# Clearing a stage's semaphores inside the following stage, on Pool, in a four-stage decoder kernel

## What was changed

The semaphores of a stage are no longer given back and cleared when the stage ends. Each stage enters them in a stack that `decoder` holds, and returns their list; the following stage takes the list and Pool clears it among its first instructions. In the last stage Pool clears the 52 semaphores of attention and recurrence in steps 59, 60 and 61 (of 0 to 63) of the ternary FFN, 20, 20 and 12 of them; the other 46 are cleared in a block of their own at the end, as before.

```diff
-def stage_memory(nc, ctx):
+def stage_memory(nc, ctx, held):
     used = []
-    def clear():
-        with nc.Block() as block:
-            @block.gpsimd
-            def _(gps):
-                for semaphore in used:
-                    gps.sem_clear(semaphore)
 ...
     def sem(name):
-        used.append(ctx.enter_context(nc.semaphore(name)))
+        used.append(held.enter_context(nc.semaphore(name)))
         return used[-1]
-    return sb, sem, clear
+    return sb, sem, used
+
+def clear_all(gps, semaphores):
+    for semaphore in semaphores:
+        gps.sem_clear(semaphore)
 ...  (in each of the four stages)
-        sb, sem, clear_semaphores = stage_memory(nc, ctx)
+        sb, sem, used = stage_memory(nc, ctx, held)
-        ctx.callback(clear_semaphores)
 ...  (linear_cross_attention, Pool)
             ln_in.power_step(gps, 0)
             context_low(0)
+            clear_all(gps, old)
 ...  (blockwise_ffn, Pool)
             gps.memset(ones[:], 1.0).then_inc(ones_ready, 1)
+            clear_all(gps, old)
 ...  (powered_wkv_ternary)
+        done = [*S.values(), *w_loaded]
+        LAST = 59
+        def clear_rest():
+            with nc.Block() as block:
+                @block.gpsimd
+                def _(gps):
+                    clear_all(gps, [semaphore for semaphore in used if semaphore not in done])
+        ctx.callback(clear_rest)
 ...  (Pool, after its constants)
             gps.wait_ge(const, CONSTS)
+            clear_all(gps, old)
 ...  (Pool, in the loop over the 64 steps of the ternary FFN)
                 if n:
                     low(n - 1)
+                if n >= LAST:
+                    clear_all(gps, done[(n - LAST) * 20:(n - LAST) * 20 + 20])
```

More of the change, by code:

```diff
@@ L70, in make_identity, with self_attention @@
                       pattern=[[-1, P]], channel_multiplier=1).then_inc(ready, 1)
-def self_attention(nc, x_dram, xT_dram, w_dram, acc):
+def self_attention(nc, x_dram, xT_dram, w_dram, acc, held):
     with ExitStack() as ctx:
-        sb, sem, clear_semaphores = stage_memory(nc, ctx)
+        sb, sem, used = stage_memory(nc, ctx, held)
         w_raw = sb("a_w_raw", [P, 4, KT * D])
@@ L379, in _ @@
                     out_proj(3, range(TB))
+    return used
 class LayerNorm:
@@ L425, in apply, with linear_cross_attention @@
         return dve.tensor_scalar(out, row, self.moments[:, i, 0:1], self.rstd[:, i:i + 1], ALU.subtract, ALU.mult)
-def linear_cross_attention(nc, ctxT_dram, w_dram, bg_dram, acc, x1_dram):
+def linear_cross_attention(nc, ctxT_dram, w_dram, bg_dram, acc, x1_dram, held, old):
     with ExitStack() as ctx:
-        sb, sem, clear_semaphores = stage_memory(nc, ctx)
+        sb, sem, used = stage_memory(nc, ctx, held)
         K, V, Q, G, O = range(5)
@@ L827, in groups, with blockwise_ffn @@
     body(TG - 1, False, False)
-def blockwise_ffn(nc, w_dram, wr_dram, br_dram, x1_dram, x2_dram):
+def blockwise_ffn(nc, w_dram, wr_dram, br_dram, x1_dram, x2_dram, held, old):
     with ExitStack() as ctx:
-        sb, sem, clear_semaphores = stage_memory(nc, ctx)
+        sb, sem, used = stage_memory(nc, ctx, held)
         NC = 2 * NB // 4
@@ L1206, with powered_wkv_ternary @@
 ROUND = 12582912.0
-def powered_wkv_ternary(nc, x2_dram, ctxT_dram, w_dram, gamma_dram, beta_dram, wu_dram, w_row_dram, wt_dram, x4_dram, out_dram):
+def powered_wkv_ternary(nc, x2_dram, ctxT_dram, w_dram, gamma_dram, beta_dram, wu_dram, w_row_dram, wt_dram, x4_dram, out_dram, held, old):
     with ExitStack() as ctx:
-        sb, sem, clear_semaphores = stage_memory(nc, ctx)
+        sb, sem, used = stage_memory(nc, ctx, held)
         V, Q, K, O = range(4)
@@ L2321, in decoder @@
                                  for name in ("x1_dram", "x2_dram", "x4_dram"))
+    held = [ExitStack() for _ in range(4)]
     with nc.sbuf_tensor("acc", [P, TG * TB, D], F32) as acc:
[L2323 to L2326, removed]
+        used = self_attention(nc, x_dram, xT_dram, w_attn_dram, acc, held[0])
+        used = linear_cross_attention(nc, ctxT_dram, w_cross_dram, bg_dram, acc, x1_dram, held[1], used)
+        held[0].close()
+    used = blockwise_ffn(nc, w_ffn_dram, wr_dram, br_dram, x1_dram, x2_dram, held[2], used)
+    held[1].close()
+    powered_wkv_ternary(nc, x2_dram, ctxT_dram, w_powered_dram, gamma_dram, beta_dram, wu_dram, w_row_dram, w_ternary_dram, x4_dram, out_dram, held[3], used)
+    held[2].close()
+    held[3].close()
 def kernel(**inputs):
```

## What the kernel has to compute

```python
def reference(x, ctx_2048, ...):
    x = _layernorm(x + _L0_attn_ref(x, L0_attn_w_qkv, L0_attn_w_out), axis=-1)       # 16 heads of 128, softmax
    x = _layernorm(x + _L0_xattn_ref(x, ctx_2048, Wq, Wg, bg, Wkv, Wo), axis=-1)     # linear attention with a gate
    x = _layernorm(x + _L0_ffn_ref(x, Wr, br, W1, W2), axis=-1)                      # 16 blocks, the 4 best kept, GELU
    x = _layernorm(x + _L1_attn_ref(x, Wq, Wk, Wv, Wo, gamma, beta), axis=-1)        # squared scores, causal
    x = _layernorm(x + _L1_xattn_ref(16, 128, 512, w, u, x, ctx_2048), axis=-1)      # WKV recurrence
    x = _layernorm(x + _L1_ffn_ref(x, W_g, W_u, W_d), axis=-1)                       # 8-bit rows, ternary weights
    return x
```

## Baseline

| | |
|---|---|
| median of three executions | 2281.43 us |
| the profiled execution, its own time | 2283.01 us |
| its span in the profile | 2281.3 us |
| mean granted TensorE clock | 0.961 of full speed |
| PE busy | 2075.7 us, 91% of the span |
| DVE / ACT / POOL busy | 1087.1 / 832.5 / 456.1 us |

### One profiled run, no edit

One profiled execution on the slowest core, in us unless ns is written; L12 is line 12 of the kernel. 1 busy time (PEld: TensorE's weight loads), 2 busy tenths in 40 slices (PEclk: granted clock), 3 DMA queues, 4 the chain that ended last, 5 costly groups with the idle time before them and its releaser, 6 DMA issues. The chain is left out here.

```text
span 2281.3 us, 29477 instructions
## 1 busy us (share of the span) xinstructions
PE 2075.7 (91%) x11200; PEld 1655.3 (73%) x11200; DVE 1087.1 (48%) x1825; ACT 832.5 (36%) x1682; POOL 456.1 (20%) x367
## 2 busy tenths in 40 slices
PE   8999999999999996899994999999588888789996
PEld 6888888888888885787783887888467666556664
DVE  2333333333333334667764531331456776888763
ACT  4333333433343333222212422222254352567542
POOL 3000200200030001111100222222123252434432
PEclk9999999999999997999997999999799999889998
DMA  4002002000200001111004220110310120251001
GB/s 185 18 31 98 18 18 92 19 18 18 92 18 18 18 18 74 56 37 37 19 1 149 93 102 29 74 50 25 114 77 1 38 75 19 112 173 49 19 19 37
DMA packets 25920, 123.12 MB, mean 54 GB/s; under 512 B 3632, under 2 KB 3696, under 8 KB 14576
## 3 DMA queue, kind: packets, MB, share of 16 engines
q1 hardware_dynamic: 23408, 113.59, 13.5%
q10 hardware_dynamic: 2432, 8.46, 1.1%
HBM read 107.29 MB, written 14.75 MB: 53 GB/s over the span
## 5 line engine op out<-in xcount | busy, mean ns | idle before, releaser
L60 PE MATMUL a_ring<-a_xT_h,a_w_h 128*128 128x512 f32 x512 | 208.6, 407 | 5.2 <-POOL a_w_l L157 2.9
L249 DVE COPY a_kT<-a_ring 128x512 f32<-128x512 f32 x64 | 44.3, 692 | 331.4 <-PE a_ring L62 315.4
L62 PE MATMUL a_ring<-a_xT_h,a_w_l 128*128 128x512 f32 x512 | 200.3, 391 | 0.0
L61 PE MATMUL a_ring<-a_xT_l,a_w_h 128*128 128x512 f32 x512 | 199.9, 390 | 0.0
L157 POOL TENSOR_TENSOR a_w_l<-a_w_raw,a_w_h 128x512 fp32r<-128x512 f32 x64 | 80.9, 1301 | 594.2 <-ACT a_w_h L163 594.1
L1090 DVE TENSOR_TENSOR c_act_m<-c_act_f,c_mask_rows 128x512 f32<-128x512 f32 x64 | 44.3, 692 | 225.9 <-ACT c_act_f L979 219.4
L922 POOL TENSOR_TENSOR c_act_l<-c_act_m,c_act_h 128x512 fp32r<-128x512 f32 x64 | 82.6, 1290 | 294.1 <-ACT c_act_h L981 294.1
L192 ACT ACTIVATE a_probs<-a_ps_s,a_negmax 128x128 f32<-128x128 f32 x256 | 90.5, 366 | 94.5 <-DVE a_negmax L256 94.5
L1508 POOL TENSOR_TENSOR d_oT_l<-d_inv_o,d_oT_h 128x512 fp32r<-128x512 f32 x64 | 87.0, 1359 | 162.0 <-ACT d_oT_h L1649 161.9
L207 ACT ACTIVATE a_v<-a_ring 128x512 f32<-128x512 f32 x64 | 38.0, 597 | 219.2 <-PE a_ring L62 216.8
L60 PEld LDWEIGHTS a_ring<-a_xT_h,a_w_h 128*128 128x128 f32 x512 | 96.4, 188 | 24.1 <-POOL a_w_l L157 7.3
(11 more groups left out here) (359 smaller groups left out, 5261.1 us busy)
## 6 DMA issues: line engine op xcount, KB each, us to landing
a_xT_raw<-in_xT_dram SPq DMA_DIRECT2D x16, 1024.0 KB, 4.8
a_w_raw<-in_w_attn_dram SPq DMA_DIRECT2D x12, 1024.0 KB, 10.2
f_raw<-in_w_ternary_dram SPq DMA_DIRECT2D x12, 1024.0 KB, 4.9
c_res<-in_w_ffn_dram SPq DMA_DIRECT2D x32, 256.0 KB, 3.2
c_mask_rows<-c_mask_dram ACTq DMA_DIRECT2D x16, 512.0 KB, 3.7
a_w_raw<-in_w_attn_dram SPq DMA_DIRECT2D x16, 256.0 KB, 6.3
acc<-in_x_dram SPq DMA_DIRECT2D x1, 4096.0 KB, 20.9
b_c_raw<-in_ctxT_dram SPq DMA_DIRECT2D x4, 1024.0 KB, 6.4
```

What stands on the lines that cost most here:

```text
L60: nc.tensor.matmul(out, st_h, mv_h, start=first, stop=False)
L61: nc.tensor.matmul(out, st_h, mv_l, start=False, stop=False)
L62: return nc.tensor.matmul(out, st_l, mv_h, start=False, stop=last)
L249: dve.tensor_copy(kT[:, j % 2], ring[2 * (j % 2) + 1][:]).then_inc(k_ready, 1)
```

## Forecast, written ahead of the run

The prediction took the stage-end gaps, where all engines stand still while Pool clears semaphores, as wholly on the path. 193 clears (12.9 us) and three second meetings (1.5 us) make 14.4 us less: 2267.0 us, between 2264.0 and 2271.0.

## Timing with the edit

New time over old: 0.9931, so faster.

The changed kernel took 2266.03 us in the median of four executions (2264.79 to 2266.47) beside 2281.7 us (2280.99 to 2282.12): a ratio of 0.9931, 95% interval [0.9914, 0.9948], or 15.7 us less. The prediction was 2267.0 us within 2264.0 to 2271.0.

What follows compares the result with a forecast made beforehand.

Steps and rivals of the forecast that it cites:

- the three second blocks: At the three stage boundaries, where Pool clears between two meetings: their second meetings go, 1.5 us.
- Where the kernel is bound: At each stage end all engines stand still while Pool clears; gaps of 3.65, 5.65, 4.72 and 8.3 us wholly on path.
- The price of a clear: In the stage-end gaps: about 0.067 us for each clear; 193 clears off the path give 12.9 us.
- a line through three gaps: Second, third and end gaps: 58, 44, 98 clears took 5.65, 4.72, 8.3 us; about 0.067 us each plus 1.75 us.
- The meetings: All engines meet before and after the clears at a stage end: about 0.5 us each; three second ones go, 1.5 us.
- Nothing counted for the clears in their new places: Early in stages (2.6 to 3.9 us) and in last steps (about 1.35 us within 2.33 us idle), Pool's clears cost nothing.
- The strongest way to no gain: Gaps are fixed block costs that stay; clears in steps 59 to 61 delay the loop about 1 us a step: about 2284 us.
- The end: Last gap, 8.3 us with 98 clears: 52 leave; 46, the first meeting and the wait for the last store remain.

## Looking back

### Why the prediction was right, and which of its terms were off

The prediction was 14.4 us less and 2267.0 us; the kernel took 15.7 us less, 2266.03 us. The main cause is that 193 semaphore clears no longer hold up all engines: 14.0 of the 15.7 us are theirs, and the rest went with the three second blocks. The four places where everything stood still took 32.53 us before and 16.79 us after: 15.74 us less, as much as lies between the medians. In the kernel before with every clear made twice, the first three gaps grew by 9.98 us for 141 clears more, 0.071 us each.

- **Where the kernel is bound.** The prediction put the gain into the gaps between stages although PE is busy for 91% of the span. Right: in the three boundary gaps no engine has any busy time, and the kernel gained what they lost.
- **The price of a clear.** The prediction had 0.067 us, from a line through three gaps with 58, 44 and 98 clears. Measured: 0.071 us at the boundaries, and 0.077 us at the end, where 52 clears less took 4.02 us off. So the 193 clears were worth 14.0 us (141 x 0.071 and 4.02), and the 12.9 us of the prediction was 1.1 us low. This is the term that was mis-sized most. The line gave all three gaps, read in slices of 0.25 us, the same 1.75 us for what is not a clear. Less what doubling the clears added, it is 1.6 us at the two boundaries (5.65 less 4.08 us, 4.72 less 3.13 us) but 1.1 us at the end (8.3 less 7.16 us), where no stage follows; the gap with the most clears had the smallest rest, and so the line came out too flat. The changed kernel agrees: the gap after the third stage has 1.0 us from the store's last data (1612.0 us) to the next row (1613.01 us), and the second meeting had some 0.55 us besides, 1.55 us together.
- **The meetings.** The prediction gave 0.5 us to each of two meetings. The one that stays takes 0.29 us where no store is awaited. What the gaps lost beyond 0.071 us a clear is 1.74 us in all, nearly 0.6 us for each second block, against 1.5 us predicted. With the second block put back at the boundaries and one clear in it, the gaps grew by 0.34, 0.36 and 0.80 us, or 0.27, 0.29 and 0.73 us without the clear. So at the first two boundaries some 0.3 us that went with the second block is not accounted for. In the kernel before, one or two packets of the instruction queue arrive in each boundary gap, and with the block back and one clear none does; whether they cost that time was not tried. Why the third gap grew more is open; it is not the store, whose last data came 3.2 us after its issue, as in the changed kernel (3.3 us).
- **Nothing counted for the clears in their new places.** Right. With the old lists cleared three times over inside the next stage the kernel took 2266.24 us beside 2266.03 us, and the last steps of the ternary FFN come every 3.6 us with and without 20 clears in them.
- **The strongest way to no gain** was that the gaps are fixed costs of ending and starting a block, which stay, and that the clears in the last steps delay the loop: about 2284 us. Both halves fell: the boundary gaps shrank by 3.38, 4.68 and 3.66 us, and the steps kept their 3.6 us. Nor did the gaps go merely because three blocks went: with the second block back but only one clear in it, the kernel took 2265.67 us, where it would have had to take about 2278.
- **The end.** 46 clears still stand there. With all 98 back the kernel took 2269.97 us (2266.39 to 2272.6), and the tail was 3.96 us longer than the changed kernel's; 3.5 us was predicted for it.

The misses in the clears and in the meetings, 1.1 and 0.2 us, go the same way, so neither hid the other. That the median came within 1.0 us of the forecast is in part luck all the same: outside the gaps, single executions differ by up to 4.6 us.

The Trainium skill, in "Runtime: NRT & Kernel Launch" under "The ~15µs preamble/postamble breakdown", gives about 355 ns for five engines to pass a barrier in the sequences around a kernel; the 0.29 us of the first boundary here agrees in size. The same table gives 1.5 us for a reset of 51 semaphores on each engine, by which a clear would be an estimated 0.03 us and 193 of them 5.7 us. The clears on Pool in this kernel cost 0.071 us, and that decides here.

### What to carry to other kernels

Work that no engine counts as busy, such as clearing semaphores, can still be a large part of a stage's boundary: look for stretches in which all engines stand still, and see whether their lengths go by a count in the source. Work that only has to be done before the same semaphore is used again can move into the next stage, to an engine whose next row waits for another engine for many times as long (here some 3 to 4 us of clears in 31 to 41 us of waiting). Price it from two or more gaps of the same kind with different counts, and test it by doubling the count. The price of the move here is that two stages' semaphores are held at once, by the source up to 142 (44 and 98) where 98 were the most before.

### What the runs showed that was not expected

Stages whose instructions are the same did not take the same time. The second stage is identical in the kernel before and in the one with every clear twice, apart from when it starts; its window in the first and then in the second:

```profile
880.30:1204.45 324.15, 280.87 (x1408) 236.84 (x1408) 220.27 (x349) 84.22 (x136) 50.86 (x50) 0.94 0.10 39
```

```profile
883.28:1204.91 321.63, 277.48 (x1408) 233.69 (x1408) 220.24 (x349) 84.35 (x136) 50.89 (x50) 0.95 0.11 40
```

2.5 us apart, with PE's granted clock at 0.94 and 0.95 in the mean and DVE, ACT and POOL busy for the same time within 0.2 us. Over the six kernels of this study the work outside the four gaps took from 2244.2 to 2248.8 us in the profiled executions, in no order that follows the clears. So a difference of up to 4.6 us between two single executions tells nothing by itself here, which is why the gaps were read instead; what sets the clock from one execution to the next was not tried.

A clear in the end block costs a little more (0.073 to 0.077 us) than at the boundaries (0.071 us). Why is open.
